# Queries and keys of each head by a seven-product block scheme instead of eight

## The chip, the core and the metric

One core of a Trainium2 chip runs the whole program. The metric is device time in microseconds (us), and lower is better. The engines that work side by side are TensorE (PE, matrix products), VectorE (DVE), ScalarE (ACT), GpSimd (POOL) and SyncE (SP, which here only issues DMAs).

## The reference

The input x is 64 sequences of 32 rows with 512 columns. What matters here is the attention block; the quantized feed-forward block behind it is not changed.

```python
h = cond(x, cond_128)                    # a mix of the 32 rows of each sequence, (64, 32, 512)
q = rms_norm(h @ Wq + bq, gq)            # Wq, Wk, Wv: 512 x 4096, 32 heads of 128
k = rms_norm(h @ Wk + bk, gk)            # the norm goes over all 4096 columns
v = h @ Wv + bv
attn = softmax(q @ k.T * 128**-0.5)      # per head, inside each sequence of 32 rows
x = x + (attn @ v) @ Wo + bo
x = x + ffn(conv(x))                     # int8 products, scale, bias
```

## The kernel before

The 2048 rows are worked in two halves of 1024 rows (HALVES, `h`), and a half in two chunks of 512 columns of the transposed activations. Each half has three stages.

**hT.** PE makes the transposed activations in eight tiles of 128x512 (L510, L499). ACT copies each tile to hTh (rounded to the fast matmul format, L660) and DVE writes the rest, tile minus hTh, to hTl (L838). Each later product of two such numbers is three matmuls: high by high, low by high, high by low.

**Heads.** For each of 32 heads one DMA brings the 512 KB of weights of queries and keys (`raw`), and POOL cuts them into a high and a low part, both 128x1024 (L360, L363, `split`). PE makes four results, queries and keys for each chunk, each of 4 blocks of the contraction by 3 matmuls of 128x512 (L472, `proj`): 48 matmuls a head, into PSUM banks 0 to 3. ACT squares each result (L675) and writes qT or kT (L679, L681) in `evac`; DVE adds the squares to `acc` (L858) and copies the scores out of PSUM (L862). PE forms the scores of head n behind the projections of head n+1 (L484). The norm is put in afterwards: PE sums `acc` over the partitions (L537, L539) and DVE forms the factors rr.

**Values and output.** A pipeline of 128 units (16 pairs of heads by 8 groups of rows) runs in `run_units`, in steps k: two half-steps of values (L554) give one group, ACT copies it out (vt, L708), then attention times values (L569, nine steps behind), oh on ACT (L722), ol on DVE (L940), and the output projection (L585, ten steps behind), which DVE adds to yacc (L947). Softmax parts of the next pair (L900 to L928) run between. POOL splits the weights of values and output; pt has to be cleared by POOL (L403) before the first softmax is transposed into it.

The order on every engine is that of the program text; semaphores tie the engines together. yacc (attention input plus bo) is formed by DVE in the head stage of each half (L843), and the row mixing for the second half (`mixing`, `biases`) is done by DVE in the head stage of the first, the copying of it (`blocks`, L652) by ACT behind the first softmax.

## Time and profile before

| | |
|---|---|
| median of three runs | 1761.19 us (1757.29 to 1762.19) |
| profiled execution, span | 1760.7 us |
| mean granted TensorE clock | 0.989 |
| hT stage, first and second half | up to 36.0, and 841.8 to 852.1 |
| heads, first and second half | 36.2 to 414.9, and 852.1 to 1230.8 |
| values and output | 421.1 to 841.8, and 1237.0 to 1656 |
| feed-forward | from 1657 |

The span runs from the first to the last instruction of the profiled execution, and the runs are timed on the device as a whole; here the two differ by about half a microsecond. Times of the table are read from the start of the span. Matmul times in the rows are latencies of pipelined instructions, so that their sum says less than the distance from one start to the next.

### The profile page before, as it was taken

What the parts mean: (1) busy time and instruction counts of PE and PEld (TensorE: products, weight loads), DVE (VectorE), ACT (ScalarE), POOL (GpSimd) and SP (SyncE); (2) the same over time, 40 slices, a digit from 0 to 9 for tenths busy, and PEclk for the clock granted to TensorE, in tenths of its full rate; (3) what the DMA queues carried; (4) which work ended last, traced back from release to release, by engine and by line L of the source; (5) the groups of instructions that cost most, each with busy time, mean ns of one, the idle gap of its engine ahead of it and who ended that gap; (6) DMA issues with size and microseconds to landing.
All of it is one profiled execution on the core that took longest, in us unless ns stands there. A gap on an engine that the chain in (4) does not pass through costs nothing.

```text
span 1760.7 us, 32542 instructions
## 1 busy us (share of the span) xinstructions
PE 1692.5 (96%) x11973; PEld 1357.5 (77%) x11980; DVE 920.4 (52%) x1632; ACT 628.4 (36%) x1356; POOL 621.4 (35%) x296
## 2 busy tenths in 40 slices
PE   5999999998999999999999999999899999999966
PEld 5888888887888888888888888887788888888611
DVE  6432332336666676666432232224766676676566
ACT  3444444443323223223444444444223323223311
POOL 3433433447322443322233433445343342242012
PEclk8999999999999999999999999999999999999988
DMA  3111111112111111102211111112111110110798
GB/s 125 39 47 48 45 39 48 48 36 84 28 33 36 48 48 36 48 13 72 85 48 48 44 39 48 48 36 72 37 49 37 48 36 26 45 48 1 181 222 224
DMA packets 37062, 102.99 MB, mean 58 GB/s; under 512 B 3728, under 2 KB 3856, under 8 KB 37008
## 3 DMA queue, kind: packets, MB, share of 16 engines
q1 hardware_dynamic: 36720, 101.20, 20.1%
q8 instruction: 36, 0.59, 0.1%
q0 software_dynamic: 144, 0.79, 0.1%
q10 hardware_dynamic: 144, 0.26, 0.1%
q14 instruction: 18, 0.15, 0.0%
HBM read 93.85 MB, written 8.39 MB: 58 GB/s over the span
## 4 chain that ended last, share of the span: by engine, by line
PE 91%; DVE 4%; DMA 2%; SPq 2%; issue 1%; ACT 1%; ACTq 0%; DVEq 0%
PE ps L472 40%; PE ps L585 20%; PE ps L554 19%; PE ps L569 6%; PE ps L484 2%; DMA xim<-x_scratch 2%; SPq L307 1%; PE ps L600 1%; PE ps L510 1%; DVE bdb L818 0%; DVE sma L900 0%; SPq L315 0%; DVE mean L881 0%; PE ps L537 0%; DVE sma L910 0%
## 5 line engine op out<-in xcount | busy, mean ns | idle before, releaser
L472 PE MATMUL ps<-hTh,wv 128*128 128x512 f32 x2048 | 637.7, 393 | 4.3 <-issue 4.0
L858 DVE TENSOR_TENSOR acc<-acc,sq 128x512 f32<-128x512 f32 x248 | 211.8, 854 | 498.7 <-ACT qT L679 264.4
L472 PEld LDWEIGHTS ps<-hTh,wv 128*128 128x128 f32 x2048 | 379.6, 188 | 84.8 <-issue 6.2
L472 PE MATMUL ps<-hTl,wv 128*128 128x512 f32 x1024 | 398.9, 390 | 0.0
L554 PE MATMUL ps<-wv,hTh 128*128 128x512 f32 x1024 | 362.0, 397 | 5.3 <-ACT vt L708 5.3
L360 POOL TENSOR_TENSOR wv<-raw,ones 128x1024 fp32r<-128x1024 f32 x96 | 183.4, 1910 | 486.6 <-PE ps L472 471.3
L722 ACT ACTIVATE oh<-ps,bvp 128x128 fp32r<-128x128 f32 x512 | 159.7, 363 | 500.9 <-PE ps L569 500.9
L675 ACT ACTIVATE sq<-ps,hcur 128x512 f32<-128x512 f32 x256 | 176.5, 689 | 416.1 <-PE ps L472 410.0
L940 DVE SCALAR_TENSOR_TENSOR ol<-ps,cst,oh 128x128 fp32r<-128x128 f32 x512 | 155.8, 346 | 237.1 <-ACT oh L722 236.0
L363 POOL TENSOR_TENSOR wv<-raw,wv 128x1024 fp32r<-128x1024 f32 x96 | 255.3, 2659 | 7.5
L360 POOL TENSOR_TENSOR woh<-raw,ones 128x1024 fp32r<-128x1024 f32 x32 | 62.4, 1950 | 508.3 <-PE ps L585 508.3
L554 PEld LDWEIGHTS ps<-wv,hTh 128*128 128x128 f32 x1024 | 193.5, 189 | 49.7 <-ACT vt L708 6.1
L585 PE MATMUL ps<-woh,oh 128*128 128x512 f32 x512 | 223.2, 436 | 2.2 <-DVE ol L940 2.2
L472 PEld LDWEIGHTS ps<-hTl,wv 128*128 128x128 f32 x1024 | 192.2, 188 | 40.9
L585 PE MATMUL ps<-wol,oh 128*128 128x512 f32 x512 | 202.4, 395 | 0.0
L585 PE MATMUL ps<-woh,ol 128*128 128x512 f32 x512 | 201.7, 394 | 0.0
L554 PE MATMUL ps<-wv,hTl 128*128 128x512 f32 x512 | 201.3, 393 | 0.0
L947 DVE TENSOR_TENSOR yacc<-yacc,ps 128x512 f32<-128x512 f32 x256 | 175.7, 686 | 25.9 <-PE ps L585 2.3
L569 PEld LDWEIGHTS ps<-pt,vt 128*128 128x128 f32 x1024 | 154.4, 191 | 24.8 <-issue 1.9
L569 PE MATMUL ps<-pt,vt 128*128 128x128 f32 x1024 | 156.3, 275 | 1.6 <-DVE pt L928 1.6
L554 PEld LDWEIGHTS ps<-wv,hTl 128*128 128x128 f32 x512 | 96.7, 189 | 22.9
L585 PEld LDWEIGHTS ps<-wol,oh 128*128 128x128 f32 x512 | 96.1, 188 | 22.4
(104 smaller groups left out, 1324.7 us busy)
## 6 DMA issues: line engine op xcount, KB each, us to landing
raw<-wqk SPq DMA_DIRECT2D x64, 512.0 KB, 3.6
raw<-wvo SPq DMA_DIRECT2D x64, 512.0 KB, 3.6
xim<-x_scratch SPq DMA_DIRECT2D x64, 256.0 KB, 14.1
sc<-x SPq DMA_DIRECT2D x2, 2048.0 KB, 10.0
xg<-x_scratch SPq DMA_DIRECT2D x16, 256.0 KB, 14.5
out<-zo SPq DMA_DIRECT2D x16, 256.0 KB, 13.3
x_scratch<-yacc SPq DMA_DIRECT2D x1, 2048.0 KB, 8.4
x_scratch<-yacc SPq DMA_DIRECT2D x2, 1024.0 KB, 9.1
```

What stands on the lines that cost most here:

```text
L360: nc.gpsimd.tensor_tensor(hi, raw[s][:], ones[:, 0:1].to_broadcast([P, PIECE]), ALU.mult).then_inc(s_cut, 1)
L363: nc.gpsimd.tensor_tensor(lo, raw[s][:], rnd(hi), ALU.subtract).then_inc(s_split, 1)
L472: last = mm(ps[:, m, :], a[s][:, w], b[:, kt, c * CHUNK:(c + 1) * CHUNK], start=kt == 0 and j == 0, stop=kt == KT - 1 and j == 2)
L484: last = mm(ps[32 * q:32 * q + 32, S0 + s, g * SEQ:(g + 1) * SEQ], qk[0][s][:, r], qk[1][s][:, r], start=True, stop=True, tile_position=(0 ...
L554: last = mm(ps[:, VB[n % 4], :], a[:, kt, g * P:(g + 1) * P], wv[four % 2][:, b, c], start=kt == 0 and j == 0, stop=kt == KT - 1 and j == 2)
L569: last = mm(ps[:, O0 + u % 2, hh * P:(hh + 1) * P], vt[:, g, d], pt[s][:, hh, g, :], start=True, stop=True)
L585: last = mm(ps[:, Y0 + u % 2, :], a[u % 2][:, hh, :], b[s][:, hh * DM:(hh + 1) * DM], start=hh == 0 and j == 0, stop=hh == 1 and j == 2)
L675: fn(sq[m][:], ps[:, m, :], ACT.Square, bias=bq if m < 2 else bk)
L722: last = fn(oh[u % 2][:, hh, :], ps[:, O0 + u % 2, hh * P:(hh + 1) * P], ACT.Identity, bias=bvp[s][:, hh:hh + 1])
L858: tt(a, a, sq[m][:], ALU.add).then_inc(s_acc, 1)
L940: last = stt(ol[u % 2][:, hh, :], ps[:, O0 + u % 2, hh * P:(hh + 1) * P], c_("bv")[:, bass.ds(2 * PT * i + 2 * (u // HG) + hh, 1)], rnd(oh ...
L947: tt(yacc[:, u % HG, :], yacc[:, u % HG, :], ps[:, Y0 + u % 2, :], ALU.add).then_inc(s_ya, 1)
```

## The change

With the two chunks of activations as the two columns of a 2x2 block matrix (upper and lower half of the contraction as rows) and keys and queries as the other, the four results take seven block products of half the contraction instead of eight: 7 x 2 x 3 = 42 matmuls of 128x512 a head.

- POOL forms the four sums of weight blocks of a head (`combine`, each 128x256), ACT the high part of all seven factors at once (`whi`, 128x1792), DVE the low part in two pieces (`wlo`, 128x768 and 128x1024). POOL also takes over the adding of squares (`add_square`).
- The same four kinds of sums of activation blocks are formed once a half: a float copy hTf by ACT beside hTh, four differences 128x1024 by DVE, four high parts by ACT, four low parts by DVE.
- Each product has a PSUM bank of its own (0 to 6), the scores bank 7. DVE combines the products in seven operations of 128x512 (`head`), ACT copies the first product to SBUF (p1), squares the results and writes qT. PE orders a head P1 P6 P7 P5 P2, scores of the head before, P3 P4, and the first head of a half P1 P2 P3 P5 P6 P7 P4.
- tT, hTf, wsh and wsl need room: wv1, woh, wol lie over them now, qT and kT over yacc. So POOL splits no value weights until the last square is added, yacc is loaded by DMA from x behind the heads, DVE adds bo to it in eight operations of 128x512 at the start of the values stage, and `mixing`, `biases` and `blocks` of the second half move into the last turn of the first half's values stage.

```diff
+ORDER = (P1, P6, P7, P5, P2, P3, P4)
+FIRST_ORDER = (P1, P2, P3, P5, P6, P7, P4)
...
+                        sp.wait_ge(s_wlo, 4 * i + (2 * h * HEADS + 2 * s - 2))
...
+                    sp.wait_ge(s_wlo, 2 * (h + 1) * HEADS + 2 * s - 2)
+                    sp.dma_start(raw[s][:, 0:PIECE], wvo[s]).then_inc(s_raw[s], 16)
+                sp.wait_ge(s_sc, (h + 1) * HEADS)
+                sp.wait_ge(s_sq, (h + 1) * PROJ)
+                sp.dma_start(yacc[:], xr[h]).then_inc(s_xa, 16)
...
+            def combine(h, n, i, s):
+                a = raw[s]
+                pool.wait_ge(s_raw[s], 16 * i + 16 * (h * LOADS + 1))
+                nc.gpsimd.tensor_tensor(a[:, S1], a[:, A21], a[:, A22], ALU.add).then_inc(s_comb, 1)
+                nc.gpsimd.tensor_tensor(a[:, S3], a[:, A11], a[:, A21], ALU.subtract).then_inc(s_comb, 1)
+                pool.wait_ge(s_comb, 4 * n + (4 * h * HEADS + 1))
+                nc.gpsimd.tensor_tensor(a[:, S2], a[:, S1], a[:, A11], ALU.subtract).then_inc(s_comb, 1)
+                pool.wait_ge(s_comb, 4 * n + (4 * h * HEADS + 3))
+                nc.gpsimd.tensor_tensor(a[:, S4], a[:, A12], a[:, S2], ALU.subtract).then_inc(s_comb, 1)
+
...
+            combine(0, 0, 0, 0)
             pool.wait_ge(s_cst, 16)
             pool.wait_ge(s_att, 6)
...
+                def add_square(n, m):
+                    a = acc[:, int(m in (0, 3)), (m in (0, 2)) * CHUNK:((m in (0, 2)) + 1) * CHUNK]
+                    pool.wait_ge(s_sq, 4 * n + (h * PROJ + m + 1))
+                    if isinstance(n, int) and n == 0:
+                        nc.gpsimd.tensor_tensor(a, sq[m][:], ones[:, 0:1].to_broadcast([P, CHUNK]), ALU.mult
+                                                ).then_inc(s_acc, 1)
+                    else:
+                        pool.wait_ge(s_acc, 4 * n + (h * PROJ + m - 3))
+                        nc.gpsimd.tensor_tensor(a, a, sq[m][:], ALU.add).then_inc(s_acc, 1)
+                def squares(n, following):
+                    if not (isinstance(n, int) and n == 0):
+                        add_square(n - 1, 3)
+                    if following is not None:
+                        combine(h, n + 2, *following)
+                    for m in range(3):
+                        add_square(n, m)
+
...
-                o_weights(0, 0, h and (s_y, h * UNITS))
-
-                pool.wait_ge(s_sc, h * HEADS + HEADS)
+
...
+            def term(s, product, factor, block):
+                bh, bl = block
+                for kt in range(KT // 2):
+                    w = slice(factor * HALFK + kt * HD, factor * HALFK + (kt + 1) * HD)
+                    for j, (a, b) in enumerate(((wsh, bh), (wsl, bh), (wsh, bl))):
+                        last = mm(ps[:, BANK[product], :], a[s][:, w], b[:, kt, :], start=kt == 0 and j == 0,
+                                  stop=kt == KT // 2 - 1 and j == 2)
+                last.then_inc(s_proj, 1)
+
...
+            def head(h, n, s):
+                first = isinstance(n, int) and n == 0
+                pe.wait_ge(s_wlo, 2 * n + (2 * h * HEADS + 1))
+                for product in FIRST_ORDER if first else ORDER:
+                    if product == P1:
+                        if first:
+                            pe.wait_ge(s_htl, h * 2 * KT + KT // 2)
+                        else:
+                            pe.wait_ge(s_p1, n + h * HEADS)
+                        term(s, P1, F11, plain(0, 0))
+                        pe.wait_ge(s_wlo, 2 * n + (2 * h * HEADS + 2))
+                    elif product == P6:
...
...
+                    elif product == P3:
...
+                            pe.wait_ge(s_q1, n + h * HEADS)
+                            scores(h, n - 1, 1 - s, isinstance(n, int) and n == 1)
+                        term(s, P3, FS4, plain(1, 1))
...
+            def whi(h, n, s):
+                act.wait_ge(s_comb, 4 * n + (4 * h * HEADS + 4))
+                fn(wsh[s][:], raw[s][:, HALFK:], ACT.Copy).then_inc(s_whi, 1)
+            whi(0, 0, 0)
             blocks(0)
...
+                    fn(hTf[d], ps[:, HB[t % 4], :], ACT.Copy).then_inc(s_hf, 1)
+                    fn(hTh[d], ps[:, HB[t % 4], :], ACT.Copy).then_inc(s_hth, 1)
+                    if t == 2 * KT - 2:
+                        high(0)
+                for j in range(1, 4):
+                    high(j)
...
+                def k0_square(n, s):
+                    act.wait_ge(s_k0, n + (h * HEADS + 1))
+                    square(n, 3, qk[1][s][:, 0:CHUNK])
+                def q_out(n, s, c):
+                    at = slice(c * CHUNK, (c + 1) * CHUNK)
+                    square(n, c + 1, qraw[:, at])
+                    if c == 0 and not (isinstance(n, int) and n < 2):
+                        act.wait_ge(s_sc, n + (h * HEADS - 1))
+                    fn(qk[0][s][:, at], qraw[:, at], ACT.Identity, scale=hc[:, 3, bass.ds(n, 1)]).then_inc(s_qt, 1)
+                def evac(n, s, last):
+                    first = isinstance(n, int) and n == 0
+                    act.wait_ge(s_proj, done(h, n, P1))
+                    if first:
+                        act.wait_ge(s_t, 4 * h + 4)
+                    else:
+                        act.wait_ge(s_q0, n + h * HEADS)
+                    fn(p1[:], ps[:, BANK[P1], :], ACT.Copy).then_inc(s_p1, 1)
+                    if not first:
+                        k0_square(n - 1, 1 - s)
+                    if not last:
+                        whi(h, n + 1, 1 - s)
+                    act.wait_ge(s_k1, n + (h * HEADS + 1))
+                    square(n, 0, qk[1][s][:, CHUNK:])
+                    act.wait_ge(s_q0, n + (h * HEADS + 1))
+                    if first and h:
+                        act.wait_ge(s_x1, 16 * h)
+                    q_out(n, s, 0)
+                    act.wait_ge(s_q1, n + (h * HEADS + 1))
+                    q_out(n, s, 1)
+
...
+                    if isinstance(i, int) and i == TURNS and k == TURN - 8 and h + 1 < HALVES:
+                        blocks(h + 1)
...
+            def wlo(h, n, s, part):
+                c = slice(0, 3 * HALFK) if part == 0 else slice(3 * HALFK, FACT)
+                dve.wait_ge(s_whi, n + (h * HEADS + 1))
+                tt(wsl[s][:, c], raw[s][:, HALFK:][:, c], rnd(wsh[s][:, c]), ALU.subtract).then_inc(s_wlo, 1)
+
...
+                def difference(j):
+                    k0, k1 = slice(0, KT // 2), slice(KT // 2, KT)
+                    c0, c1 = slice(0, CHUNK), slice(CHUNK, HROWS)
+                    a, b = ((hTf[:, k0, c1], hTf[:, k0, c0]), (hTf[:, k1, c1], tT[:, 0]),
+                            (hTf[:, k1, c1], hTf[:, k0, c1]), (hTf[:, k1, c0], tT[:, 1]))[j]
+                    tt(tT[:, j], a, b, ALU.subtract).then_inc(s_t, 1)
+                def low(j):
+                    dve.wait_ge(s_th, 4 * h + j + 1)
+                    tt(tTl[:, j], tT[:, j], rnd(tTh[:, j]), ALU.subtract).then_inc(s_tl, 1)
...
+                def head(n, s, last):
+                    first = isinstance(n, int) and n == 0
+                    early = isinstance(n, int) and n < 2
+                    bq, bk = hc[:, 0, bass.ds(n, 1)], hc[:, 1, bass.ds(n, 1)]
+                    at = n + (h * HEADS + 1)
+                    dve.wait_ge(s_p1, at)
+                    dve.wait_ge(s_proj, done(h, n, P6))
+                    tt(u2[:], ps[:, BANK[P6], :], p1[:], ALU.add).then_inc(s_u2, 1)
+                    if not last:
+                        wlo(h, n + 1, 1 - s, 0)
+                    dve.wait_ge(s_proj, done(h, n, P7))
+                    dve.wait_ge(s_u2, at)
+                    tt(u3[:], ps[:, BANK[P7], :], u2[:], ALU.add).then_inc(s_u3, 1)
+                    dve.wait_ge(s_proj, done(h, n, P5))
+                    tt(u2[:], ps[:, BANK[P5], :], u2[:], ALU.add).then_inc(s_u5, 1)
+                    dve.wait_ge(s_u3, at)
+                    if not early:
+                        dve.wait_ge(s_sc, n + (h * HEADS - 1))
+                        dve.wait_ge(s_sq, 4 * n + (h * PROJ - 4))
+                    elif first and h:
+                        dve.wait_ge(s_x1, 16 * h)
+                    stt(qk[1][s][:, CHUNK:], ps[:, BANK[P5], :], bk, u3[:], ALU.add, ALU.add).then_inc(s_k1, 1)
+                    if not first:
+                        dve.wait_ge(s_qt, 2 * n + 2 * h * HEADS)
+                        dve.wait_ge(s_sq, 4 * n + (h * PROJ - 1))
+                    dve.wait_ge(s_proj, done(h, n, P2))
+                    stt(qraw[:, 0:CHUNK], ps[:, BANK[P2], :], bq, p1[:], ALU.add, ALU.add).then_inc(s_q0, 1)
+                    if not last:
+                        wlo(h, n + 1, 1 - s, 1)
+                    if not first:
+                        score_out(n - 1)
+                    dve.wait_ge(s_proj, done(h, n, P3))
+                    dve.wait_ge(s_u5, at)
+                    stt(qraw[:, CHUNK:], ps[:, BANK[P3], :], bq, u2[:], ALU.add, ALU.add).then_inc(s_q1, 1)
+                    dve.wait_ge(s_proj, done(h, n, P4))
+                    stt(qk[1][s][:, 0:CHUNK], ps[:, BANK[P4], :], bk, u3[:], ALU.add, ALU.add).then_inc(s_k0, 1)
+
...
+                    if isinstance(i, int) and i == 0 and 2 <= k < 2 + HG:
+                        dve.wait_ge(s_xa, 16 * h + 16)
+                        tt(yacc[:, k - 2, :], yacc[:, k - 2, :], bo[:], ALU.add)
+                    if isinstance(i, int) and i == TURNS and h + 1 < HALVES:
+                        if k in (FILL + 1, FILL + 4):
+                            mixing(CHUNKS + (k - FILL) // 4)
+                        elif k == FILL + 7:
+                            biases(h + 1)
```

## Rows read from the trace of the kernel before

**Rows 1.** The page, part 1: busy time, share of the span, instructions of three engines.

```profile
PE 1692.5 (96%) x11973; PEld 1357.5 (77%) x11980; DVE 920.4 (52%) x1632; ACT 628.4 (36%) x1356; POOL 621.4 (35%) x296
```

**Rows 2.** The page, part 4: what the chain that ended last is made of.

```profile
PE 91%; DVE 4%; DMA 2%; SPq 2%; issue 1%; ACT 1%; ACTq 0%; DVEq 0%
```

**Rows 3.** Stretches of the span: length, busy PE, PEld, DVE, ACT, POOL, granted clock, DMA share, GB/s.

```profile
58.00:394.00 336.00, 333.87 (x3209) 270.54 (x3210) 103.32 (x142) 151.04 (x255) 131.77 (x58) 1.00 0.15 44
...
436.00:444.00 8.00, 7.83 (x25) 6.41 (x26) 5.50 (x10) 3.41 (x9) 0.00 (x0) 0.60 0.15 58
```

**Rows 4.** The chain in order of time, first half's heads: start, length; one row a head.

```profile
58.66 11.13 PE ps L472 x48
...
392.05 11.13 PE ps L472 x48
```

**Rows 5.** Groups of instructions by form, the head stage's own.

```profile
L472 PE MATMUL ps<-hTh,wv 128*128 128x512 f32 x2048 | 637.7, 393 | 4.3 <-issue 4.0
...
L858 DVE TENSOR_TENSOR acc<-acc,sq 128x512 f32<-128x512 f32 x248 | 211.8, 854 | 498.7 <-ACT qT L679 264.4 <-ACT kT L681 234.3
...
L862 DVE TENSOR_SCALAR sc<-ps 128x256 f32 x60 | 24.6, 410 | 0.0
```

**Rows 6.** The same view: prices for the operations that are added.

```profile
L360 POOL TENSOR_TENSOR wv<-raw,ones 128x1024 fp32r<-128x1024 f32 x96 | 183.4, 1910 | 486.6 <-PE ps L472 471.3 <-DMA raw<-wqk 15.3
...
L947 DVE TENSOR_TENSOR yacc<-yacc,ps 128x512 f32<-128x512 f32 x256 | 175.7, 686 | 25.9 <-PE ps L585 2.3
...
L708 ACT ACTIVATE vt<-ps 128x512 f32<-128x512 f32 x128 | 76.0, 597 | 0.0
...
L434 POOL TENSOR_TENSOR xg<-xg,rows 128x512 f32<-128x512 f32 x16 | 21.4, 1348 | 94.4 <-DMA xg<-x_scratch 94.4
...
L696 ACT ACTIVATE smb<-sma 128x512 f32<-128x512 f32 x32 | 20.2, 631 | 77.2 <-DVE sma L910 77.2
...
L979 DVE SCALAR_TENSOR_TENSOR zz<-ps,st,rows 128x512 f32<-128x512 f32 x16 | 11.9, 744 | 0.0
...
L734 ACT ACTIVATE qwb<-qwi 128x2048 bf16<-128x2048 int8 x1 | 1.9, 1912 | 4.2 <-DMA qwi<-qw 4.2
```

**Rows 7.** Timeline, POOL and DVE beside each other: start, length, what it waited for.

```profile
300.39 0.77 ACT L679 ACTIVATE qT<-ps,hcur 128x512 f32<-128x512 f32 x1
...
301.28 0.69 DVE L858 TENSOR_TENSOR acc<-acc,sq 128x512 f32<-128x512 f32 x1 [2.41 <-ACT qT L679]
...
308.02 1.89 POOL L360 TENSOR_TENSOR wv<-raw,ones 128x1024 fp32r<-128x1024 f32 x1 [7.22 <-PE ps L472]
...
309.19 1.28 DVE L858 TENSOR_TENSOR acc<-acc,sq 128x512 f32<-128x512 f32 x1 [1.86 <-ACT kT L681]
...
310.00 2.72 POOL L363 TENSOR_TENSOR wv<-raw,wv 128x1024 fp32r<-128x1024 f32 x1
```

**Rows 8.** Instructions of single lines, alone: least, median and largest length in ns.

```profile
L363 POOL TENSOR_TENSOR wv<-raw,wv x96: 2357/2722/3264, 16.5 to 1552.6; 128x1024 fp32r<-128x1024 f32 x96
...
L261 DVE TENSOR_TENSOR sc<-cst,att x3: 1224/1224/1545, 9.5 to 49.0; 128x1024 f32<-128x1024 f32 x3
```

**Rows 9.** Timeline, from the last projection to the first output product, both halves.

```profile
414.70 0.39 PE L472 MATMUL ps<-hTl,wv 128*128 128x512 f32 x1
...
417.27 3.55 POOL L403 MEMSET pt<- 128x2048 f32 x2 [6.61 <-PE ps L484]
...
421.09 0.48 PE L554 MATMUL ps<-wv,hTh 128*128 128x512 f32 x1
...
444.10 0.48 PE L585 MATMUL ps<-woh,oh 128*128 128x512 f32 x1
...
1230.55 0.39 PE L472 MATMUL ps<-hTl,wv 128*128 128x512 f32 x1
...
1258.83 0.48 PE L585 MATMUL ps<-woh,oh 128*128 128x512 f32 x1 [2.20 <-DVE ol L940]
```

**Rows 10.** Timeline of DVE, the second half's bias blocks where POOL was idle.

```profile
44.52 1.95 DVE L818 SCALAR_TENSOR_TENSOR bdb<-bdb,cst,bsh 32x256 fp32r<-32x256 f32 x4
```

More of the change, by code:

```diff
@@ L71, in program @@
         cst = sb("cst", [P, PACK_COLS], f32)
[L72 removed]
+        bo = sb("bo", [P, DM], f32)
         ones = sb("ones", [P, P], f32)
[L74 to L75 removed]
+        hc = sb("hc", [P, 4, HEADS], f32)
         convb = sb("convb", [P, GROUPS], f32)
@@ L82, in program @@
         atts = sb("atts", [P, GROUPS], f32)
-        yacc = sb("yacc", [P, HG, DM], f32)
+        rest = ExitStack()
+        yacc = sb("yacc", [P, HG, DM], f32, rest)
+        rest.close()
+        qk = [[sb(f"{n}T{i}", [P, HROWS], f32) for i in range(2)] for n in "qk"]
         def c_(name):
@@ L120, in program @@
         phase = ExitStack()
+        wv = [wv0, sb("wv1", [P, 2, 2 * PIECE], f32r, phase)]
+        woh = [sb(f"woh{i}", [P, PIECE], f32r, phase) for i in range(2)]
+        wol = [sb(f"wol{i}", [P, PIECE], f32r, phase) for i in range(2)]
         vt = sb("vt", [P, HG, VN], f32, phase)
@@ L214, in program, with done @@
         VB, Y0, S0, O0 = (0, 1, 6, 7), 2, 4, 4
+        BANK = {P1: 0, P2: 1, P3: 2, P4: 3, P5: 4, P6: 5, P7: 6}
+        BS = 7
+        HB = (3, 4, 5, 6)
+        def done(h, n, product):
+            order = FIRST_ORDER if isinstance(n, int) and n == 0 else ORDER
+            return TERMS * n + (h * PRODS + order.index(product) + 1)
         def rnd(t):
@@ new lines, in square @@
+                def square(n, m, src):
+                    if not (isinstance(n, int) and n == 0):
+                        act.wait_ge(s_acc, 4 * n + (h * PROJ + m - 3))
+                    fn(sq[m][:], src, ACT.Square).then_inc(s_sq, 1)
+                def k0_square(n, s):
[7 more added lines that the diff above has]
+                    fn(qk[0][s][:, at], qraw[:, at], ACT.Identity, scale=hc[:, 3, bass.ds(n, 1)]).then_inc(s_qt, 1)
@@ L837, in _ @@
                     d = (slice(None), t % KT, slice((t // KT) * CHUNK, (t // KT + 1) * CHUNK))
-                    tt(hTl[d], ps[:, VB[t % 4], :], rnd(hTh[d]), ALU.subtract).then_inc(s_htl, 1)
-                if h:
-                    dve.wait_ge(s_x1, 16 * h)
-                dve.wait_ge(s_x, 16 * h + 16)
-                tt(yacc[:], xin.rearrange("p (g n) -> p g n", g=HG),
-                   rows[:, 0:1, :].to_broadcast([P, HG, DM]), ALU.add)
-                if h == 0:
-                    biases(1)
-                    for c in range(CHUNKS, HALVES * CHUNKS):
-                        mixing(c)
```

319 lines of the change are left out of this document (186 added, 133 removed).

## The prediction

> **What bounds the kernel now.** I read the shares of busy time first [rows 1]: PE is busy 96% of the span, DVE 52%, ACT and POOL about 36%. The chain that ended last lies 91% on PE [rows 2], so what is taken from PE counts as long as nothing else takes its place. The stretch of the heads shows PE without a gap at the full clock, 333.9 of 336 us [rows 3]. In the chain in order of time two heads lie (392.05 - 58.66) / 28 = 11.91 us apart, and the 48 matmuls of one take 11.13 us up to the end of the last, so one takes (11.13 - 0.39) / 47 = 0.2285 us [rows 4, 5]. 48 of them are 10.97 us, and the scores and turns of the loop are the other 0.94. A half has 30 such heads and two without scores behind them: 30 x 11.91 + 2 x 10.97 = 379 us.
>
> **What is removed.** 42 matmuls are 9.60 us. With 31 scores inside and, as an estimate, 2 us for loop turns of two heads instead of four, a half's heads are 32 x 9.60 + 31 x 0.94 + 2 = 338 us, 10.6 a head. That is 41 us less in each half, **81 in both**, if PE stays the bound. Without the cost of the turns it is 85.
>
> **Can the others keep 10.6 us?** Prices of 128x512: DVE with an input in PSUM 0.69, with a scalar as well 0.74, the scores' copy 0.41 [rows 5, 6]; from SBUF alone 0.69 for 512 [rows 7] and 1.22 for 1024 columns [rows 8], so 0.96 for 768. ACT from PSUM 0.60, from SBUF 0.63, and by the 1.91 us for 2048 columns 1.70 for 1792 [rows 6]. Next to each other such operations start about 0.1 us before the last has ended, which I leave as the allowance for handing over (0.1 from ACT to DVE, 301.16 to 301.28 [rows 7]).
>
> - DVE: u2, u3, u5 at 0.69, four with a bias at 0.74, wlo 0.96 and 1.22, scores 0.41: 7.6 us.
> - ACT: p1 0.60, four squares at 0.63, whi 1.70, two qT at 0.63 to 0.77: 6.2 us.
> - POOL: an addition of 512 columns is 1.35 us in the mean, with waits for its input outside it; the least of the 1024 wide one is 2.36, so one column costs some 2.1 ns and 256 of them 0.72 [rows 6, 8]. Four squares at 1.27 to 1.35 and four sums at 0.72 are 8.0 to 8.3 us.
>
> None of these sums is over 10.6. But they form a ring, which is the tightest place: whi 1.70, wlo 0.96, u3, u5, k1, q0 2.86, wlo 1.22, scores 0.41, q1 0.74, then on ACT square and qT 1.3, p1 0.60, the last key square 0.63, and whi of the next head. That is 10.4 us by durations and some 9.6 with starts overlapping by 0.08 to 0.1.
>
> And two of its members collide. At 308.02 POOL starts an operation of 1.89 us, DVE wants two SBUF tensors at 309.19 and needs 1.28 instead of 0.69 us: it ends 0.56 after POOL's end at 309.91. Then POOL's next takes 2.72 where the least is 2.36 [rows 7, 8]. So DVE operations with two SBUF inputs and POOL's take turns; of the new ones in the ring that concerns wlo alone, since the seven combinations read one input from PSUM. The Trainium skill says the same (SBUF — State Buffer, Who interferes with whom): the port pair is an exclusive lock, the loser blocks fully, and a two-input DVE operation contends with a GpSimd one that reads SBUF. By that rule, the trace agrees; nothing in my sum depends on it.
>
> I walked one head through by these prices, with P1 starting at 0. ACT does p1 at 1.6, key square at 2.1, whi 2.6 to 4.3. POOL adds the last square 2.9 to 4.1 and starts the first sum, so wlo waits 0.4 and ends at 5.6. k1 ends at 7.5, q0 at 8.1. POOL's sums end at 7.6, and its next square is ready at 8.2; the second wlo wants the port at 8.05, so it is first, by 0.2 us. q1 ends at 10.3, k0 at 11.5, qT at 11.6, and p1 of the next head waits for PE (12.1). The ring has half a microsecond left, POOL (8.2 plus 1.9 us of DVE's turns) about as much. PE stays the bound, but narrowly.
>
> **What the ends of the stages cost.**
>
> - *Start of a half.* Each tile is copied twice by ACT (0.60 more, the last in front of PE's third product). Behind the last tile DVE does one low part, three differences and four low parts of 1024 columns: 0.69 + 7 x 1.22 = 9.2, with ACT's queue of two tiles and one high part (some 2.6) ahead of it 11.8 us. P4 then starts at 11.8 where four products without a wait would let it start at 8.5, and the second head's P6 waits 1.8 more for wlo. With the tiles' copies 7.5 us a half, between 3 (tiles hidden) and 11 (the port, and a fall of the clock). Both: **15**.
> - *From heads to output.* Now the first output product comes 444.10 - 414.93 = 29.2 and 28.1 us behind the last projection [rows 9]. wv0 was split during the last heads; afterwards POOL begins it with the last square, 3 us behind the last product. Two splits at 1.91 + 2.4 put the values' start at 11.7 instead of 6.2 (421.09), two more with output weights end at 16, the clearing of pt (3.55, done at 6 now) at 19.5, the first transposed softmax at 22.8. Then eight additions of bo and two softmax operations read two SBUF tensors while POOL splits three more pieces without a pause up to 33; each waits for the end of an operation of some 2.4 us. The first ol is ready at about 39, where PE stands from 27 on. That is 10 and 11 us more, and for the second half 3.2 us for a fall of the clock, by the stretch in which the granted clock was 0.60 for 8 us behind a pause [rows 3], which so far befalls the first half alone. Bounds: 5 if POOL's work leaves the additions alone, 15 a half. Both: **24**.
> - *Start of the kernel.* combine(0) stands ahead of the mixing product on POOL, and whi ahead of `blocks` on ACT, so hT starts 7 us later; but it waited for the bias blocks until 24 anyway. **1**, at most 7.
> - *Last turn of the first values stage.* DVE takes in two `mixing` (two passes of 1.22 each) and `biases` (L818 alone 1.95 [rows 10], with the rest 3.9), ACT `blocks` 2.5. A unit takes (841.8 - 421.1) / 128 = 3.3 us of PE there by the table, of which DVE uses some 2 (ol, yacc and a softmax part): the cover holds 1.3 of each block. **5**, 0 to 9.
> - *Feed-forward.* One more DMA is issued ahead of that of qwi: **0.5**, 0 to 1.
>
> The moves of yacc onto a DMA cost nothing: it is issued behind the last square and has 20 us until its first use; if it were late, the same additions would slip. The removed addition of DVE was hidden.
>
> Sum: -81 + 15 + 24 + 1 + 5 + 0.5 = -35.5. Against the profiled execution's 1760.7 us of span this gives 1725; the median of the runs is 0.5 higher, so **1726**.
>
> **Rivals.**
>
> - *The ends are mostly covered (0.12).* Costs of 12 to 25 us instead of 45: 1690 to 1704. For it: each end cost rests on an order of queues that I walked, and the same start costs cannot be seen in the trace. Against it: POOL's splits of wv0 can't start earlier than the last square.
> - *The ring is the bound (0.20).* If POOL's square gets the port ahead of the second wlo, that waits 1.2 us more, and the ring takes 10.0 + 1.2 + 0.1 = 11.3 us a head. The heads then take 32 x 11.3 = 361.6, saving 17.4 a half, and with 45.5 at the ends the kernel is at 1761 - 35 + 45.5 = **1772**, slower. For it: the order hangs on 0.2 us. Against it: the square becomes ready only 0.6 us behind the end of k1, ACT's operation being in between, and wlo 0.6 behind it too, always in the same order. It decides from 11.9 - 0.7 = 11.1 us a head on: there the 22.7 us of a half's ends are eaten. The skill's lock by whole instructions (same page and section) is what would make this wait so long; by a sharing of the port instead, wlo would lose half of that.
> - *PE pays in clock (0.05).* Pauses below a microsecond in every head could bring the clock down: at 0.95 in the heads 34 us are lost, 1760. Against it: it stays at 1.00 through all heads now [rows 3], and the walk has no pause in steady state.
>
> **Numbers.** The likeliest case, PE bound in the heads with the ends as costed, has 0.63; its own range is 1705 to 1749, from end costs of 26 to 68 us and 81 to 85 saved. Under it and the rivals the range that holds 8 in 10 is 1696 to 1770. What a measurement can tell from no change is 0.3%, 5 us. Faster: the likeliest, the first rival and a ring at 10.7 to 11.0, 0.77; same 0.06; slower 0.17.
>
> **What the profile after would show.** Heads 10.5 to 10.7 us apart, PE without a wait for DVE or ACT inside them; wlo of 1024 columns near 1.22, not 2.4; POOL busy 75 to 80% there. A wait of PE of 3 to 4 us for tTl in the first head of a half, of some 5 us for POOL's split before the values, and of some 10 us for ol before the first output product. The prediction is wrong if the distance of heads is over 11 us, or if the first output product comes sooner than 34 or later than 44 us behind the last product of the heads.

## The result and the profile after

The changed kernel takes 1732.93 us in the median of four runs (1731.55 to 1734.27), the kernel before on the same chip 1760.33 (1757.29 to 1762.19): a ratio of 0.9843 [0.9829, 0.9857]. On another chip, with five rounds, 1729.75 and 1760.49, 0.9832 [0.9819, 0.9845]. So it is faster by 27 to 31 us where 35 was forecast, inside the range. The profiled execution took 1731.55 us with a span of 1729.6, and the mean granted clock was 0.976. The time of one execution is thus some 2 us above its span; the half microsecond given with the time before set numbers of different executions beside each other.

The page after, part 1 (busy us, share of the span, instructions) and the first line of part 4 (the chain by engine):

```profile
PE 1619.7 (94%) x11596; PEld 1290.1 (75%) x11596; DVE 1179.9 (68%) x1981; ACT 676.9 (39%) x1316; POOL 920.2 (53%) x679
...
PE 83%; DVE 6%; DMA 3%; issue 2%; POOL 2%; SPq 2%; ACT 1%; DVEq 0%; POOLq 0%; ACTq 0%
```

Against [rows 1, 2] PE has lost 73 us of busy time, but the chain now lies 83% on it instead of 91%: waits have come in that were not there. DVE gained 260 us and POOL 299. The chain in order of time (start, length, work) shows where:

```profile
60.37 9.87 PE ps L551 x42
...
366.61 9.87 PE ps L551 x42
...
382.92 1.86 POOL wv L422
...
392.37 2.12 POOL woh L422
...
397.28 3.51 POOL pt L488 x2
...
403.76 6.98 DVE yacc L1163 x3
```

The two rows of PE are 29 heads apart: (366.61 - 60.37) / 29 = 10.56 us a head, where 10.6 was forecast and [rows 4] give 11.91. Behind the heads the chain leaves PE for splits of weights, the clearing of `pt` and three additions of `bo`. Stretches of the span, columns as in [rows 3]:

```profile
60.00:377.00 317.00, 317.00 (x3220) 254.01 (x3209) 220.60 (x302) 174.05 (x240) 276.12 (x234) 1.00 0.15 50
377.00:424.00 47.00, 28.99 (x198) 22.98 (x185) 33.60 (x45) 11.50 (x21) 36.04 (x18) 0.81 0.33 112
```

PE is busy for all 317 us of the heads at the full clock; POOL fills 276.1 / 317 = 87% of it, above the 75 to 80% that I had forecast, DVE 70%. (The forecast share left out DVE's turns at the port, 1.9 us a head, which the walk had counted; a POOL instruction that waits for its turn is shown as busy.) In the 47 us behind them PE works for 29.

By stages, from start to start of PE's own instructions (y0 is the first output product, the sum is that of the spans):

| stage | before | after | difference |
|---|---|---|---|
| start to first projection | 36.01 | 33.17 | -2.8 |
| heads, half 1 | 378.69 | 346.57 | -32.1 |
| last projection to y0 | 29.40 | 40.91 | +11.5 |
| y0 to last output product | 397.46 | 405.43 | +8.0 |
| to the first projection of half 2 | 10.48 | 12.89 | +2.4 |
| heads, half 2 | 378.51 | 346.55 | -32.0 |
| last projection to y0 | 28.28 | 40.91 | +12.6 |
| y0 to last output product | 397.36 | 399.11 | +1.8 |
| rest (feed-forward) | 104.5 | 104.06 | -0.4 |

The first half's start in the timeline after (start, length, instruction, and in brackets the idle time in front of it with what ended it), and the stretch in which the low parts are waited for:

```profile
36.29 1.06 ACT L800 ACTIVATE tTh<-sc 128x1024 fp32r<-128x1024 f32 x1 [1.32 <-DVE sc L1021]
...
39.10 0.50 PE L551 MATMUL ps<-hTh,wsh 128*128 128x512 f32 x1 [2.97 <-DVE hTl L1033]
...
42.49 4.62 DVE L1026 TENSOR_TENSOR tTl<-sc,tTh 128x1024 fp32r<-128x1024 f32 x4
...
43.76 0.80 PE L551 MATMUL ps<-tTh,wsh 128*128 128x512 f32 x1 [3.00 <-DVE tTl L1026]
...
53.87 0.51 PE L551 MATMUL ps<-tTh,wsh 128*128 128x512 f32 x1 [1.22 <-DVE wsl L999]
...
40.00:48.00 8.00, 5.00 (x15) 3.65 (x14) 7.07 (x7) 5.25 (x5) 0.00 (x0) 0.57 0.00 0
```

PE waits 3 us for the last tile, 3 us for the low part of the first difference, and in the second head 1.2 us for the low weights. From there on it has no such wait. Behind the second wait the clock is at the lower of its two levels, 1.2 GHz, for a while (0.57 granted in the mean of these 8 us): eight matmuls start 0.43 us apart instead of 0.23.

Groups by form, columns as in [rows 5], are the prices of what was added:

```profile
L448 POOL TENSOR_TENSOR acc<-acc,sq 128x512 f32<-128x512 f32 x248 | 361.5, 1479 | 78.5 <-ACT sq L819 78.3
...
L410 POOL TENSOR_TENSOR raw<-raw 128x256 f32<-128x256 f32 x64 | 89.2, 1394 | 0.0
...
L791 ACT ACTIVATE wsh<-raw 128x1792 fp32r<-128x1792 f32 x64 | 108.9, 1701 | 9.5 <-POOL raw L414 7.1 <-PE ps L717 2.4
...
L999 DVE TENSOR_TENSOR wsl<-raw,wsh 128x768 fp32r<-128x768 f32 x64 | 80.8, 1263 | 43.6 <-ACT wsh L791 43.6
L999 DVE TENSOR_TENSOR wsl<-raw,wsh 128x1024 fp32r<-128x1024 f32 x64 | 77.3, 1208 | 0.0
...
L1075 DVE SCALAR_TENSOR_TENSOR kT<-ps,hc,u 128x512 f32<-128x512 f32 x64 | 47.0, 735 | 0.0
```

ACT's 1.701 us was forecast as 1.70, the combination's 0.735 as 0.74, the second `wsl` of 1024 columns as 1.22 (1.208). The first, of 768 columns, was put at 0.96 and takes 1.263, 0.3 more: the turn of the port that the walk had given it as a wait of 0.4. POOL's square takes 1.48 in the mean, where 1.27 to 1.35 was the price: the median of the 248 is 1.30, and 60 of them, those that meet `wsl`, take over 1.5. Likewise the sum of L410, which meets the first `wsl`, takes 1.39 where 0.72 was the price.

### The profile page after: what moved, and what is told of

It is laid out like the page before. It is cut to its first block, busy times and chain, and to the rows that moved or that the text cites. A ratio compares the mean times of both kernels' runs of the same rounds, so it can differ in the third digit from the quotient of the medians.

```text
span 1729.6 us, 33218 instructions
## 1 busy us (share of the span) xinstructions
PE 1619.7 (94%) x11596; PEld 1290.1 (75%) x11596; DVE 1179.9 (68%) x1981; ACT 676.9 (39%) x1316; POOL 920.2 (53%) x679
## 4 chain that ended last, share of the span: by engine, by line
PE 83%; DVE 6%; DMA 3%; issue 2%; POOL 2%; SPq 2%; ACT 1%; DVEq 0%; POOLq 0%; ACTq 0%
PE ps L551 34%; PE ps L717 20%; PE ps L686 19%; PE ps L701 6%; DMA xim<-x_scratch 2%; PE ps L572 2%; SPq L359 1%; DVE yacc L1163 1%; POOL acc L448 1%; DVE sc L1021 1%; PE ps L650 1%; DMA raw<-wvo 1%; DVE pt L1153 0%; POOL pt L488 0%; SPq L367 0%
## 5 line engine op out<-in xcount | busy, mean ns | idle before, releaser
L448 POOL TENSOR_TENSOR acc<-acc,sq 128x512 f32<-128x512 f32 x248 | 361.5, 1479 | 78.5 <-ACT sq L819 78.3
L551 PE MATMUL ps<-tTh,wsh 128*128 128x512 f32 x512 | 202.0, 395 | 8.1 <-DVE tTl L1026 5.6
L551 PE MATMUL ps<-tTh,wsl 128*128 128x512 f32 x512 | 201.2, 393 | 0.0
L551 PE MATMUL ps<-tTl,wsh 128*128 128x512 f32 x512 | 200.3, 391 | 0.0
L999 DVE TENSOR_TENSOR wsl<-raw,wsh 128x768 fp32r<-128x768 f32 (+1 forms) x128 | 158.2, 1236 | 43.6 <-ACT wsh L791 43.6
L819 ACT ACTIVATE sq<-kT 128x512 f32<-128x512 f32 x128 | 80.7, 630 | 218.4 <-DVE kT L1075 218.2
L551 PE MATMUL ps<-hTh,wsh 128*128 128x512 f32 x384 | 158.7, 413 | 6.1 <-DVE hTl L1033 6.1
L551 PE MATMUL ps<-hTl,wsh 128*128 128x512 f32 x384 | 152.4, 397 | 0.0
L551 PE MATMUL ps<-hTh,wsl 128*128 128x512 f32 x384 | 152.0, 396 | 0.0
L1061 DVE TENSOR_TENSOR u<-ps,p 128x512 f32<-128x512 f32 x64 | 44.2, 691 | 126.1 <-PE ps L551 123.8
```

What stands on the lines that cost most here:

```text
L448: nc.gpsimd.tensor_tensor(a, a, sq[m][:], ALU.add).then_inc(s_acc, 1)
L551: last = mm(ps[:, BANK[product], :], a[s][:, w], b[:, kt, :], start=kt == 0 and j == 0, stop=kt == KT // 2 - 1 and j == 2)
L819: fn(sq[m][:], src, ACT.Square).then_inc(s_sq, 1)
L999: tt(wsl[s][:, c], raw[s][:, HALFK:][:, c], rnd(wsh[s][:, c]), ALU.subtract).then_inc(s_wlo, 1)
L1061: tt(u2[:], ps[:, BANK[P6], :], p1[:], ALU.add).then_inc(s_u2, 1)
```

## The experiments

Every ratio is to the kernel before on the same chip. The edits are to the changed kernel.

**The additions of `bo` moved away from the splits** (`e1_late_bo`): they go to the end of the last turn of the values stage.

```
-  if isinstance(i, int) and i == 0 and 2 <= k < 2 + HG:
+  if isinstance(i, int) and i == 0 and k == YLEAD:
       dve.wait_ge(s_xa, 16 * h + 16)
-      tt(yacc[:, k - 2, :], yacc[:, k - 2, :], bo[:], ALU.add)
+  if isinstance(i, int) and i == TURNS and TURN - 8 <= k < TURN - 8 + HG:
+      tt(yacc[:, k - TURN + 8, :], yacc[:, k - TURN + 8, :], bo[:], ALU.add)
```

> The changed kernel with one move: the eight additions of bo stand in the last turn of the values stage (steps 24 to 31), where a unit leaves VectorE 1.3 us free, instead of steps 2 to 9. Theory (the first output product waits for VectorE, whose two-input additions take turns with GpSimd's splits): five or six of the eight additions cost a GpSimd operation each, so the first output product comes 28 to 31 us behind the last product of the heads instead of 41, the span falls from 1729.6 by 18 to 26 us, to 1704 to 1712. Rival (the stage waits for the clearing of pt and the first transposes, which end 24 us behind the last product, and for ScalarE's copies): the additions fill time that is lost anyway, and the span falls by under 5 us.

Measured: 1713.07 us, 0.9742 [0.9722, 0.9761]. The first output product comes 30.92 and 30.93 us behind the last projection instead of 40.91, and the wait that was 11 us is 0.73. In their new place the additions cost PE two waits of 0.83 and 1.1 us in each half's last turn.

```profile
410.00 0.47 PE L717 MATMUL ps<-woh,oh 128*128 128x512 f32 x1 [0.73 <-DVE ol L1174]
```

**The splits held back instead** (`e2_pool_waits`): the additions stay, POOL waits for the first `ol` before its next three splits (`pool.wait_ge(s_ol, h * UNITS + 1)` ahead of them).

> The changed kernel, with GpSimd waiting for the first ol of a half before it splits the next value and output weights (three splits, first needed six units, some 19 us, later). The additions of bo stay where they are. Theory (the turns at the port make the additions dear, not their number): the eight additions take 0.6 to 0.7 us each, the first output product comes 9 to 11 us sooner (30 to 32 us behind the last product of the heads), and the span falls by 15 to 22 us to 1708 to 1715, if the splits are still in time. Rival (VectorE simply has too many operations ahead of the first ol): unchanged within 3 us, or longer, since the splits come late.

Measured: 1710.67 us, 0.9726 [0.971, 0.9742]; y0 after 32.45 and 32.00 us. The timeline of the changed kernel first, with POOL's splits between, that of this run below it:

```profile
400.88 2.85 DVE L1153 STREAM_TRANSPOSE pt<-sma 32x512 f32<-32x512 f32 x4 [3.06 <-POOL pt L488]
...
403.76 6.98 DVE L1163 TENSOR_TENSOR yacc<-yacc,bo 128x512 f32<-128x512 f32 x3
...
405.07 2.35 POOL L422 TENSOR_TENSOR wv<-raw,ones 128x1024 fp32r<-128x1024 f32 x1
...
407.50 2.70 POOL L425 TENSOR_TENSOR wv<-raw,wv 128x1024 fp32r<-128x1024 f32 x1
...
420.65 0.77 PE L717 MATMUL ps<-woh,oh 128*128 128x512 f32 x1 [11.03 <-DVE ol L1173]
```

```profile
405.08 1.90 DVE L1164 TENSOR_TENSOR yacc<-yacc,bo 128x512 f32<-128x512 f32 x3
```

Three additions take 6.98 us beside the splits and 1.90 with POOL idle: the same instructions, 2.3 us each against 0.63. The second and third end at 407.96 and 410.74, each some 0.55 us behind the end of a split (407.42 and 410.20). So it is the pair that costs, and not either side alone: move one of them, and 8.5 to 10 us a half are gone. The whole time falls by 17 to 22 us in these two runs.

**The bias blocks in three pieces** (`e3_spread_bias`), at steps FILL + 7, + 9 and + 11 of the last turn instead of all at FILL + 7.

```
-  elif k == FILL + 7:
-      biases(h + 1)
+  elif k in (FILL + 7, FILL + 9, FILL + 11):
+      biases(h + 1, (k - FILL - 7) // 2)
```

> The changed kernel with the bias blocks of the second half made in three pieces (0.8, 1.2 and 2.0 us of VectorE) at steps 19, 21 and 23 of the last turn instead of 4 us in one at step 19. Theory (a unit's cover on VectorE is 1.3 us, and a longer block stops TensorE and lets its clock fall): the wait of 3.1 us at 765 us and the slow matmuls behind it vanish, and the span falls by 4 to 7 us. Rival (the wait there comes from the mixing passes, or VectorE is simply late by the sum of all of it): under 2 us.

Measured: 1726.06 us, 0.9807 [0.9791, 0.9823]. The first half's values take 399.56 us instead of 405.43, and this wait in the trace of the changed kernel is gone:

```profile
765.63 1.95 DVE L992 SCALAR_TENSOR_TENSOR bdb<-bdb,cst,bsh 32x256 fp32r<-32x256 f32 x4
...
768.28 0.80 PE L717 MATMUL ps<-woh,oh 128*128 128x512 f32 x1 [3.09 <-DVE ol L1173]
```

Against the changed kernel the block and what follows it cost 5.9 us of this stage, of which 3.1 are the wait; by the whole times it is 4 to 7 us, and the intervals just touch. Behind the wait the changed kernel's matmuls start 0.43 us apart instead of 0.23, at the lower clock. But that second part does not come with every such wait. `e1_late_bo` and `e4_low_first` have the same block and the same wait (3.09 and 3.10 us), and behind it their clock stays at 1.00. The stretch behind the wait, in the changed kernel and in `e1_late_bo`:

```profile
768.00:775.00 7.00, 6.72 (x19) 5.48 (x20) 2.62 (x6) 0.34 (x2) 0.00 (x0) 0.54 0.00 0
```

```profile
755.23 0.50 PE L717 MATMUL ps<-woh,oh 128*128 128x512 f32 x1 [3.09 <-DVE ol L1174]
...
755.00:762.00 7.00, 6.77 (x33) 5.70 (x34) 4.47 (x10) 1.12 (x4) 0.00 (x0) 1.00 0.00 0
```

In `e4_low_first` the first half's values take 402.15 us, 2.6 above this run: there the block costs little more than its wait.

**The values' first split earlier** (`e7_early_split`): wv0's first half is split between the squares of the last two heads. This kernel also had the late additions of `bo`, so it stands against `e1_late_bo`; its expectation does not say that.

```
-  squares(HEADS - 2, None)
-  squares(HEADS - 1, None)
-  add_square(HEADS - 1, 3)
...
   for m in range(2):
+      if m:
+          squares(HEADS - 1, None)
+          add_square(HEADS - 1, 3)
```

> The changed kernel, with the first split of value weights (4.3 us) ahead of the squares of the last head, where GpSimd has no sums of weights to form. Theory (GpSimd's queue from the last square over two splits, the output weights and the clearing of pt to the first transposes is the path): the whole queue moves up by about 4 us, the values start 4 us sooner and the first output product 3 to 4 us sooner, in both halves; the span falls by 6 to 9 us. Rival (VectorE's additions alone set the first output product, and its operations only find more of GpSimd's at the port): the values start sooner and the first output product stays, under 2 us.

Measured: 1717.95 us, 0.9764 [0.9747, 0.978]: no gain over `e1_late_bo` (1713.07). The values start 7.51 us behind the last projection instead of 11.8, but y0 stays at 31.57 and 31.02. The time went one step on, into a wait of POOL for a DMA:

```profile
392.92 1.90 POOL L422 TENSOR_TENSOR woh<-raw,ones 128x1024 fp32r<-128x1024 f32 x1 [6.06 <-DMA raw<-wvo]
```

**The same edit with nothing else** (`e9_early_alone`).

> The changed kernel with the early first split of value weights and nothing else; the run e7_early_split also had bo added late, against its description. There the values started 4.3 us sooner (7.5 instead of 11.8 us behind the heads), but the first output product came no sooner than with the late bo alone (31.6 and 31.0 against 30.9 us), since GpSimd waited 6 us for the DMA of the output weights, which is issued behind the 2 MB of yacc. Theory (that DMA and the turns at the port set the first output product): 40 to 41.5 us behind the heads as in the changed kernel, the span within 3 us of 1729.6. Rival (GpSimd's queue is the path): 36 to 38 us, 6 to 9 us less.

Measured: 1730.79 us, 0.9833 [0.9816, 0.985]; values after 8.46 and 7.51 us, y0 after 41.34 and 41.05. No gain either.

**The low parts of the differences sooner** (`e4_low_first`): `low(0)` ahead of the last tile, the others between the differences.

> The changed kernel, with VectorE's work behind the last tile of a half in another order: the first low part before the last tile's, and each further low part as soon as its difference is done, instead of three differences and then four low parts. Theory (the first head of a half waits for VectorE's chain): TensorE's wait of 3.4 us for tTl shrinks to under 1 us at its first place, the whole by 1.5 to 3 us a half, the span by 3 to 6 us. Rival (ScalarE's high parts set the pace, or the second head's wait for wlo takes it over): under 1 us in all.

Measured: 1729.17 us, 0.9824 [0.9806, 0.9841]; heads 344.60 and 346.02 us, 2.0 and 0.5 less. The gain is below what I expected and, in time, not above what the measurement can tell. In the first half the wait for tTl shrank from 3.00 to 0.49 and one of 0.59 us, but that for the last tile grew from 2.97 to 3.27 and that for the weights from 1.22 to 1.98, so that 1.1 of the 1.9 us are paid back. Most of the 2.0 us is the clock: it stays at 1.00 there, where it had been 0.57, and in the second half, where it is again at the lower level for a while, only 0.5 us are left.

```profile
43.02 0.50 PE L551 MATMUL ps<-tTh,wsh 128*128 128x512 f32 x1 [0.49 <-DVE tTl L1026]
...
51.97 0.50 PE L551 MATMUL ps<-tTh,wsh 128*128 128x512 f32 x1 [1.98 <-DVE wsl L999]
...
39.00:47.00 8.00, 6.43 (x25) 4.65 (x26) 7.97 (x8) 5.00 (x5) 0.00 (x0) 1.00 0.00 0
```

**How far away is the ring? PE made shorter** (`e6_short_p4`): the seventh product is one matmul instead of six. It leaves out five sixths of that product.

```
+  if product == P4 and (kt or j):
+      continue
```

> The changed kernel, with one matmul instead of six for the seventh product (P4), so that the keys of the first chunk are not the reference's. TensorE has 37 matmuls a head, 9.4 us with the scores. Theory (TensorE bound now, the ring of ScalarE and VectorE close behind it at about 10.0 us): heads lie 9.9 to 10.1 us apart, not 9.4, and TensorE shows waits in every head; the span falls by 29 to 42 us. Rival one (TensorE alone counts): 9.4 us a head, 72 us less. Rival two (the ring is already the bound at 10.56): no change in the distance of heads.

Measured: 1697.05 us, 0.9641 [0.9618, 0.9663]; heads 330.60 and 330.58 us, a head every 10.08 us. TensorE alone would allow 10.56 - 5 x 0.2285 = 9.42. A window of this run, and two rows of the waits in it (total us, times, longest):

```profile
100.00:340.00 240.00, 230.84 (x2417) 177.38 (x2417) 177.77 (x240) 136.30 (x192) 222.54 (x191) 1.00 0.17 52
```

```profile
POOL acc L448 <- ACT sq L821: 15.6, 24, 0.7
...
PE ps L553 <- DVE wsl L1001: 9.2, 24, 0.4
```

So the heads could come 0.48 us sooner than they do, and no more. POOL is busy 222.5 / 240 = 93% there, but it waits for ACT's square in each of the 24 heads, 0.65 us, so its own queue is not what sets 10.08. The chain of this stretch goes round through ACT (p1, key square, whi) and DVE (wlo, u3, u5, k1, q0, wlo, scores, q1) and back to ACT, which is the ring of the prediction.

**The ring made longer** (`e5b_ring_longer`): the second `wsl` is formed twice, the second time behind the first, with the same values.

```
   c = ...
+  if part:
+      tt(wsl[s][:, c], raw[s][:, HALFK:][:, c], rnd(wsh[s][:, c]), ALU.subtract).then_inc(s_twice, 1)
+      dve.wait_ge(s_twice, n + (h * HEADS + 1))
```

> The changed kernel, with the low part of 1024 columns (1.21 us on VectorE) formed twice in every head, the second behind the first. VectorE's work grows from 8.1 to 9.4 us a head, less than the 10.56 us between heads. Theory (a ring of ScalarE and VectorE of 10.08 us, as the run with the short seventh product showed, stands 0.5 us behind TensorE): the ring grows by 1.21 to 1.25 us to 11.3 us (11.2 to 11.8 with another turn at the port), TensorE waits in every head, the heads of a half take 22 to 26 us longer, the span is 1729.6 + 44 to 55 = 1774 to 1785, slower than the kernel before. Rival (the load of the engines counts, not the ring): VectorE still has 1.2 us to spare, the distance stays 10.56 and the span within 5 us.

Measured: 1833.88 us, 1.0424 [1.0408, 1.044]; heads 393.93 and 397.48 us, 12.13 us apart in the first half and 12.2 in the second. I had expected 11.2 to 11.8 and a span of 1774 to 1785, and it is 1829.5; 10.08 + 1.21 would be 11.3. The timeline tells what the other 0.8 us are:

```profile
221.93 1.21 DVE L1001 TENSOR_TENSOR wsl<-raw,wsh 128x1024 fp32r<-128x1024 f32 x1
...
222.27 4.26 POOL L449 TENSOR_TENSOR acc<-acc,sq 128x512 f32<-128x512 f32 x2 [0.67 <-ACT sq L820]
...
223.18 2.20 DVE L1003 TENSOR_TENSOR wsl<-raw,wsh 128x1024 fp32r<-128x1024 f32 x1
```

POOL's square starts while the first copy runs, and the second takes 2.20 us instead of 1.21, in 62 of the 64 heads. That is the wait from which the rival of the prediction was made, seen at last. And the windows show a kernel bound by none of its engines:

```profile
100.00:350.00 250.00, 223.18 (x2147) 172.47 (x2146) 195.16 (x228) 118.69 (x168) 213.83 (x164) 1.00 0.14 44
```

```profile
PE ps L552 <- DVE wsl L1003: 81.7, 61, 3.2
```

PE is busy 89% of this stretch, POOL 86%, DVE 78%, ACT 47%, and the heads are 1.6 us longer: one more operation of DVE, which had 30% of its time free, delays every head. This is a bound by a ring of ACT and DVE, and it is DVE's operation that lengthens it; POOL enters by the turns at the port. POOL has the same instructions as before; its busy time a head grows from 9.2 to 10.4 us by longer turns at the port, and still it is idle for 14% of the time.

**All of it together** (`e8_all`): the late additions, the waiting splits, the bias blocks in pieces, the low parts sooner and the early split.

> All four moves together: bo added late, GpSimd waiting for the first ol, bias blocks in three pieces, low parts interleaved, first value split early. By the theory the costs are at separate places and mostly add up, though the late bo and the waiting GpSimd both take away the same turns at the port: 22 to 30 us for these two, 4 to 7 for the bias blocks, 3 to 6 for the low parts, 4 to 8 for the early split, so a span of 1685 to 1700. If a common cause behind them (the clock, or softmax on VectorE) takes over, 1700 to 1715.

Measured: 1700.02 us, 0.9646 [0.9625, 0.9667], at the upper end of what was expected; y0 after 29.34 and 29.25 us.

**The first output weights loaded ahead of `yacc`** (`e10_weights_first`): the same with the wait from `e7_early_split` taken away, by issuing the DMA of the first output weights ahead of the 2 MB of `yacc`.

```
-  sp.dma_start(yacc[:], xr[h]).then_inc(s_xa, 16)
-  with sp.Fori(1, PAIRS) as i:
+  for s in range(2):
+      sp.wait_ge(s_split, 2 + (h * VP + s - 1))
+      sp.dma_start(raw[s][:, 0:PIECE], wvo[2 + s]).then_inc(s_raw[s], 16)
+      if s == 0:
+          sp.dma_start(yacc[:], xr[h]).then_inc(s_xa, 16)
+  with sp.Fori(2, PAIRS) as i:
```

> All the moves of e8_all, and the DMA of the first output weights issued ahead of that of yacc, whose first use is now late. Theory (with the other costs gone, GpSimd's 6 us wait for that DMA holds the clearing of pt, and with it the first transposes): POOL does the output weights without a wait, pt is cleared 5 us sooner, the first output product comes 25 to 27 us behind the heads instead of 29.3, the span falls by 4 to 9 us below that of e8_all (1700.2), to 1691 to 1696. Rival (softmax on VectorE is the path there, pt's clearing was in time): within 1.5 us.

Measured: 1689.98 us (1688.75 to 1694.13), 0.9611 [0.9595, 0.9628]. It beats both kernels. y0 comes after 26.29 and 25.08 us, sooner than before the change ([rows 9]: 29.4 and 28.3):

```profile
385.06 1.89 POOL L426 TENSOR_TENSOR woh<-raw,ones 128x1024 fp32r<-128x1024 f32 x1
...
403.92 0.47 PE L723 MATMUL ps<-woh,oh 128*128 128x512 f32 x1 [1.65 <-DVE ol L1186]
```

The output weights are split without a wait. Against `e8_all`, in the profiled executions, y0 comes 3.1 and 4.2 us sooner, 7 us in all, and that is what this move is worth; by the ratios, 0.9646 and 0.9611, the two kernels are 6 us apart, by the medians, taken on two chips, 10. The heads take 344.46 us in both halves and the values 399.8; the mean clock is 0.991.

**The changed kernel once more** (`e0_after_again`).

> The changed kernel again, as it is, beside the others on the same chip, so that the small differences can be read against it: ratio to the kernel before 0.984 within 0.0015, profiled span within 2 us of 1729.6.

Measured: 1729.75 us (1729.41 to 1732.06), the second ratio in the section on the result.

## Why the prediction was right, step by step

| term | forecast | measured |
|---|---|---|
| heads, 64 of them | -81 | -81.4 |
| start of a half, both | +15 | +19.7 |
| heads to output, both | +24 | +24.1 |
| start of the kernel | +1 | -2.8 |
| values stages | +5 | +9.7 |
| feed-forward | +0.5 | -0.4 |
| sum | -35.5 | -31.1 |

- **Heads: right.** 32 x 10.56 = 337.9 us against 338. The walk of one head came out nearly to the tenth. The margin that it found, half a microsecond, is what `e6_short_p4` measures: 10.56 - 10.08 = 0.48. Its order at the port, the second `wsl` ahead of POOL's square, is in the trace in all 64 heads, and so the rival of the ring did not come. This is the timeline of one head after:

```profile
202.04 0.60 ACT L842 ACTIVATE p<-ps 128x512 f32<-128x512 f32 x1 [0.57 <-PE ps L551]
...
203.06 1.70 ACT L791 ACTIVATE wsh<-raw 128x1792 fp32r<-128x1792 f32 x1
...
204.79 1.25 DVE L999 TENSOR_TENSOR wsl<-raw,wsh 128x768 fp32r<-128x768 f32 x1 [0.67 <-ACT wsh L791]
...
208.48 1.21 DVE L999 TENSOR_TENSOR wsl<-raw,wsh 128x1024 fp32r<-128x1024 f32 x1
208.80 4.55 POOL L448 TENSOR_TENSOR acc<-acc,sq 128x512 f32<-128x512 f32 x3 [0.65 <-ACT sq L819]
```

- DVE has the port at 208.48, POOL comes at 208.80: 0.3 us, also in the median over the heads, where the walk said 0.2. `e5b_ring_longer` shows what lies on the other side of it.
- **Start of a half: mechanism right, size off.** 346.57 - 337.9 = 8.7 us in each, and 2.4 more before the second half's first projection, against 7.5 each. The rows account for the 8.7: waits of 2.97 for the last tile, 3.00 for tTl and 1.22 for the second head's weights, and 1.7 for the matmuls at the lower clock. The sum had 3.3 for tTl, 1.8 for the weights and, as what is left of 7.5, 2.4 for the tiles' second copies. These 2.4 are what passes before the first projection of the second half. What it had not is the wait for the last tile, which comes from ACT's order: the high part of the first difference stands ahead of that tile's copies, and ACT waits 1.32 us for it and works 1.06. The fall of the clock was in the upper bound only. And the wait for tTl stands in front of P5, the fourth product of the first head, not in front of P4, the last. `e4_low_first` shows that DVE's chain behind the last tile can be put in another order, but that of 1.9 us which the one wait gives back others take 1.1.
- **Heads to output: right**, 11.5 and 12.6 us, with the cause that was named: V at 11.78 (11.7 forecast), y0 at 40.91 in both halves where the walk said 39. That the sum met 24 to a tenth is luck: it had 3.2 us for a fall of the clock in the second half alone, and what came instead is a y0 that is 1.9 us later than walked in each half, of which POOL's wait for the output weights, 0.90 us in the first half, is one part. `e1_late_bo` and `e2_pool_waits` each take away 8.5 to 10 us of it with the additions or with the splits. That half of the term is shown; the other, POOL's work that starts behind the last square, is shown by `e10_weights_first`, which had to remove both it and the wait for the DMA behind it. The clock does fall there, 0.81 in the mean, but PE then stands waiting 11.03 us for ol, so that slower matmuls ahead of that wait can hardly have set y0; what the fall costs lies behind y0, in the term of the values stages.
- **Start of the kernel: wrong in sign.** I took hT's wait for the bias blocks, 24 us, as fixed, and PE's first product of them does start at 24.25 before and 23.98 after. What I put at nothing is the clock. Before, PE stood 5.34 us ahead of that product, and the clock between 22 and 33 us was 0.53; after, the mixing products come later and run into it without a wait, and the clock is 1.00. From there to the first projection it is 11.8 us before and 9.2 after, in spite of the second copy of each tile. No run takes this apart; the rows are these, before and after (the first of each has 8 small matmuls of hT):

```profile
24.84 1.91 PE L510 MATMUL ps<-bd,sc 128*128 128x128 f32 x8
...
22.00:33.00 11.00, 7.63 (x31) 6.87 (x32) 5.38 (x6) 2.97 (x8) 1.41 (x1) 0.53 0.15 50
```

```profile
24.30 1.05 PE L650 MATMUL ps<-bd,sc 128*128 128x128 f32 x8
...
22.00:33.00 11.00, 9.26 (x61) 7.91 (x61) 6.47 (x9) 6.65 (x15) 0.00 (x0) 1.00 0.15 49
```

- **Values stages: the term mis-sized.** 8.0 and 1.8 us instead of 5. The first holds the bias blocks, 5.9 by `e3_spread_bias` against the 5 forecast for all of that turn: a wait of 3.1 and, in this execution, almost as much again at the lower clock. What I left out is the clock behind a wait, and it explains the rest too. Behind the 11 us for ol PE runs at the lower level for almost 6 us in both halves. The 16 us from y0 on, first half, before and after:

```profile
444.10:460.10 16.00, 16.00 (x82) 13.38 (x81) 11.48 (x23) 4.19 (x13) 0.00 (x0) 1.00 0.00 1
```

```profile
420.60:436.60 16.00, 15.95 (x66) 13.25 (x67) 9.69 (x20) 3.05 (x9) 0.00 (x0) 0.82 0.00 0
```

That is the 1.8 us of the second half and the 2.1 that `e3_spread_bias` leaves in the first. In `e10_weights_first` the clock is 1.00 behind y0, and of its 399.81 us in each half 1.9 are the two waits for the late additions; in `e1_late_bo`, second half, the clock is 1.00 too, and 399.37 less 1.93 of waits is the 397.4 of before.
- **Feed-forward:** 0.4 less; within what two executions differ.

Of the rivals, covered ends (1690 to 1704) was what the kernel could have been: `e10_weights_first` has it at 1690, but by edits, not by itself. What I held against this rival, that the splits of wv0 cannot start earlier than the last square, is true of the order written and of nothing else: `e7_early_split` starts one earlier. PE at a lower clock in steady heads did not come: 1.00 through 317 us. A slip without effect: the likeliest case's own range should start at 1761 - 85 + 26 = 1702, not 1705.

## What to carry to other kernels

When work is taken from the busiest engine and handed to three others, add up each of them, and then add up the ring of waits that goes through several: here the sums were 6 to 8 us of 10.6 (POOL's, with its turns at the port, 9.2), and the ring had 0.48 us left. A VectorE operation with two SBUF inputs put beside a row of GpSimd ones costs by their length, not by its own; let one side wait, or move it to where the other is idle. An earlier start pays only as far as the next thing in line is early too: the early split gained nothing until the DMA behind it was moved as well, and then y0 came 7 us sooner over both halves. Price a wait of the busiest engine together with the clock behind it, and look at the clock before calling a difference of 2 or 3 us an effect of an edit: the same wait cost 3 us in one run and 6 in another.

## What the runs showed of the hardware

- Three VectorE additions of 512 columns took 1.90 us alone and 6.98 beside GpSimd splits that followed each other without a pause: the second and third ended some 0.55 us behind the end of a split. The Trainium skill says so in its rule of the exclusive lock (SBUF — State Buffer, Who interferes with whom), and the trace agrees. GpSimd pays as well: its square of 512 columns took 1479 ns in the mean with a median of 1297, and up to 2347.
- A ring of waits between ScalarE and VectorE set the pace of the heads in `e5b_ring_longer` while PE was busy 89%, GpSimd 86%, VectorE 78% and ScalarE 47%. No row of busy shares shows this; the waits view does, with 81.7 us of PE's for one line.
- Behind a wait of 3.09 us for `ol` matmuls started 0.43 us apart, at a granted clock of 0.54, where 0.23 is the spacing at 2.4 GHz, and wait and aftermath cost 5.9 us. Behind the same wait in `e1_late_bo` (3.09) and `e4_low_first` (3.10) the clock was 1.00 and the spacing 0.23. So the same program position can pay this price or not, and the runs do not show what decides.
